# Edges counted coarse then fine during the load of x, the slice weights' product moved to the joining stage, and the first edge loads moved between tiles

## The chip, the cores and the metric

The kernel runs on one core of a Trainium2 chip: TensorE (matmul), VectorE, ScalarE, GpSimd and SyncE run side by side and are tied by semaphores; 16 DMA engines move data. The metric is the device time of one execution in microseconds, here the median of several runs.

## The reference, cut to what matters

One graph layer on 6250 nodes of 256 features with 200000 edges sorted by destination, three parts that add up:

```python
xn = _layernorm(x)                              # plus, below: x itself
h = (xn @ W).reshape(n, 8, 32)                  # graph attention over edges and self loops
alpha = leaky_relu(a_src[src] + a_dst[dst], 0.2)
coef = softmax of alpha over the edges of one dst
out = segment_sum(h[src] * coef, dst)
Q, K = elu(q) + 1, elu(k) + 1                   # linear attention on xn, then an MLP ("mix")
KV = einsum(K, v); Z = 1 / (Q . K.sum()); msg = Q . KV * Z
x = x + out + bias + mix
...
slice_weights = softmax((x_mid @ W_slice + b_slice) / clip(temperature, 0.1, 5.0))
x = x + (tokens per slice, attention among them, spread back by slice_weights) @ W_out
```

In the last part x_mid is layernorm(x) @ W_x + b_x, so the product of W_x and W_slice over the temperature can be formed once, as a matrix `wc` and a row `bc`; they depend on weights only.

## The kernel before, in words

The program has four blocks one after the other, with a barrier between them: `prologue`, `edges_and_mix`, `continued`, `slices`. Each engine runs its own list of instructions in the order in which the code is written; waits are on semaphores by count.

**prologue** works on 50 tiles of 125 nodes. All of x is loaded into `acc`, 12 tiles first and 38 later. `pipeline` writes each engine's loop: per round it calls the engine's steps in the order given, with some steps one or two tiles ahead; `head` rounds of two tiles are written out, with a function `between` called after each tile, then follows a hardware loop. Per tile VectorE takes statistics (`stats`, tile t+2), normalises (`normed`, t+1), forms the keys (`keys`, t: min(exp, 1) + relu), counts (`counted`) and adds the logits of self loops (`self_logits`). ScalarE turns variances into factors (`deviations`, t+2), takes exp, relu and values from PSUM (`keys_values`, t), copies the transposed tile `xnT` (t+1) and the projections (`projected`, t). TensorE forms keys and values (`pA_K`), the projection `h` (`pA_H`), the transposes of the next tile, and the sum of keys times values. GpSimd adds x and xn for later (`residual`), and after the first seven tiles it also writes out the edge records (`edge_records`: source, destination, start of a node, penalties) for the DRAM tables `rec`, `pen`, `dsti_d`. SyncE stores xnT, h and the self rows of each tile, and then gives the buffer of xnT free (`xnT_free`).

The **count**: for each of the 51 window borders (multiples of 125 in the destinations) VectorE compares all edges, 125x1600, with the border and adds up, one border per tile. After the loop the counts become, by small products on TensorE and steps on VectorE, the **schedule**: `sched`, `wbase` and `wbneg` hold for each of 832 groups of 256 edges where it starts and to which window it belongs. Then VectorE splits `ad_all` into three bf16 parts, builds the block-diagonal matrices `kvd` and `ksd` of keys and values with sixteen operations on 32x32 blocks, scales half of `w1`, and TensorE and VectorE form `wc` and `bc` from W_x and W_slice in turns.

**edges_and_mix** runs over 104 batches of 8 groups. SyncE reads eight offsets from `sched` into registers (`offsets`) and loads the batch's records, destinations (broadcast to 125 partitions) and penalties (`edge_loads`); before the loop it does so for batches 0 and 1. GpSimd gathers the rows of h with 16 indirect DMAs per batch into `ring`, as soon as the records are there (`rec_in`). ScalarE reads the windows of a batch in two halves of four values.

**continued** joins nodes that lie across groups: SyncE loads the rows of continued nodes, GpSimd gathers the nodes' own rows, VectorE takes running maxima and weighs them, TensorE sums them in seven blocks, and GpSimd scatters seven blocks of totals. **slices** uses `wc` and `bc`.

Of the kernel before, what the change touches and what calls it, by code (L numbers as in the profile page):

```python
# [5 lines left out]
I32 = mybir.dt.int32  # L6
# [7 lines left out]
H, C = 8, 32  # L14
# [29 lines left out]
def program(nc, x, src, dst, gnn_W, att_src, att_dst, gnn_bias, Wq, Wk, Wv, Wm, W1, W2, g1, b1, g2, b2,  # L44
# [20 lines left out]
    def sem(ctx, name):  # L65
        return ctx.enter_context(nc.semaphore(name))
# [12 lines left out]
    with top:  # L79
# [20 lines left out]

        apart = sem(top, "apart")

# [13 lines left out]
        edges_and_mix(nc, sb, ps, sem, linker, locals())  # L116
        continued(nc, sb, ps, sem, linker, locals())
# [27 lines left out]
def prologue(nc, sb, ps, sem, linker, v):  # L145
# [8 lines left out]
    wq, wm, w1, w2, rows, bias1, wc, bc, kvd, ksd, ad3 = (v[k] for k in "wq wm w1 w2 rows bias1 wc bc kvd ksd ad3".split())  # L154
    with ExitStack() as ctx:
        wkv = sb(ctx, "wkv", [128, KD, 2 * D])
# [29 lines left out]
        junk = sb(ctx, "junk", [P, HALF], mybir.dt.bfloat16)  # L186
        cnt = sb(ctx, "cnt", [P, W1C])
        cdiff = sb(ctx, "cdiff", [P, W1C])
# [7 lines left out]
        cols = sb(ctx, "cols", [W1C, 6])  # L196
# [9 lines left out]
        wx = sb(ctx, "wx", [128, KD, INNER])  # L206
        wsl = sb(ctx, "wsl", [128, 128])
        bxc = sb(ctx, "bxc", [128, 4])
        brow = sb(ctx, "brow", [1, INNER])
        bsl = sb(ctx, "bsl", [1, FD])  # L210
        tmp1 = sb(ctx, "tmp1", [1, FH])
        itemp = sb(ctx, "itemp", [128, FH])
# [47 lines left out]
        cnt_ready = sem(ctx, "cnt_ready")  # L260
# [3 lines left out]
        dve_w = sem(ctx, "weight_steps")  # L264
# [4 lines left out]
        def _(sp):  # L269
# [24 lines left out]
            pipeline(sp, 2, [(1, store), (0, free)])  # L294
# [8 lines left out]
        def _(pool):  # L303
# [25 lines left out]
                            pattern=[[1, W1C]], channel_multiplier=-1).then_inc(consts, 1)  # L329
            link(g.memset(big50[:], 0.0))  # L330
# [5 lines left out]
            g.memset(ad_all[:, NT, :], 0.0)  # L336
            g.memset(wsl[:], 0.0).then_inc(consts, 1)
# [13 lines left out]
            pool.wait_ge(dstf_ready, 1)  # L351
            pool.wait_ge(rows_in, 64)
# [18 lines left out]
            def edge_records(n):  # L371
# [6 lines left out]
                elif n == 2:  # L378
                    g.tensor_copy(recs[:, :, 0], src_i[:])
# [14 lines left out]
        def _(act):  # L394
# [16 lines left out]
            with nc.allow_non_contiguous_dma(reason="a few columns"):  # L411
                load(vcols[:, 0, :], v["g1"].rearrange("(k p) -> p k", p=128))
                load(vcols[:, 1, :], v["b1"].rearrange("(k p) -> p k", p=128))
                load(bxc[:], v["b_x"].rearrange("(k p) -> p k", p=128))
            load(wx[:], v["W_x"].rearrange("(k p) n -> p k n", p=128))
            act.wait_ge(consts, 13)
            load(wsl[0:FD, 0:FD], v["W_slice"])
            load(wsl[FD:, FD:], v["W_slice"])
            load(bsl[:], v["b_slice"].rearrange("(a n) -> a n", a=1))
            load(itemp[:], v["temperature"].rearrange("a h b c -> (a h b c)").partition_broadcast(128))  # L420
            act.wait_ge(setup, 1)
# [28 lines left out]
            pipeline(act, 2, [(2, deviations), (0, keys_values), (1, transposed), (0, projected)])  # L450

        @block.vector
        def _(dve):
            d = nc.vector
            link = linker(dve, dve_chain)
            dve.wait_ge(weights_in, 48)
# [9 lines left out]
            d.memset(zeros[:], 0.0)  # L466
            d.memset(kvd[:], 0.0)
            d.memset(ksd[:], 0.0)
            d.memset(vst[:, :, :, 128], 1.0).then_inc(setup, 1)
            dve.wait_ge(x_in, 32)  # L470
            dve.wait_ge(dstf_ready, 1)
            dve.wait_ge(consts, 13)

            def count(w):

                d.tensor_scalar(junk[:], dst_f[:, 1:], thr[:, bass.ds(w, 1)], 0.0, ALU.is_lt, ALU.add,
                                accum_out=cnt[:, bass.ds(w, 1)]).then_inc(cnt_ready, 1)
# [25 lines left out]
            def counted(t, q, u):  # L503
                dve.wait_ge(cnt_ready, t + 1)
                count(t)
            d.memset(junk[:], 0.0).then_inc(cnt_ready, 1)

            def late_x(n):
                if n == XH - 3:
                    dve.wait_ge(weights_in, 80)  # L510
            pipeline(dve, 2, [(1, normed), (2, stats), (0, keys), (0, counted), (0, self_logits)], (XH - 2) // 2, late_x)
            dve.wait_ge(pro_out, 96)
            dve.wait_ge(cnt_ready, NT + 1)
            count(NT)
            dve.wait_ge(cnt_ready, NT + 2)
            link(d.memset(cdiff[:, NT:], 0.0))
            d.tensor_tensor(cdiff[:, 0:NT], cnt[:, 1:], cnt[:, 0:NT], ALU.subtract).then_inc(dve_s, 1)
            dve.wait_ge(pe_s, 1)
            link(d.tensor_copy(cols[:, 0:2], psS[0:W1C, 0:2]))
            d.tensor_scalar(kjunk[:], iota_k[:], cols[:, 1:2], 0.0, ALU.is_lt, ALU.add, accum_out=cols[:, 2:3]).then_inc(dve_s, 1)  # L520
            dve.wait_ge(dve_s, 2)
            dve.wait_ge(pe_s, 2)
            link(d.tensor_copy(cols[:, 3:4], psS[0:W1C, 2:3]))
# [60 lines left out]
        def _(pe):  # L584
# [43 lines left out]
            for c in range(2):  # L628
                q = slice(c * (NG // 2), (c + 1) * (NG // 2))
                if c:  # L630
                    pe.wait_ge(dve_s, 4)
# [1167 lines left out]
```

## Time and profile before

| | us |
|---|---|
| three runs, median (lowest to highest) | 3028.43 (3026.73 to 3033.75) |
| the profiled execution, own time | 3032.05 |
| its span | 3030.0 |
| TensorE busy, share of the span | 2219.8, 73% |
| VectorE | 2091.1, 69% |
| ScalarE | 1625.7, 54% |
| GpSimd | 1992.9, 66% |

Times in the rows are counted from the start of the span. The busy share is a mean over four stages with different limits, so a stage is read by itself: first the busy times of a stretch, then who waits for whom there, then the instructions in order of time. In the rows PE is TensorE, PEld its weight loads, DVE VectorE, ACT ScalarE, POOL GpSimd, SP SyncE; a q behind a name is the engine's instruction queue, where DMA issues stand. What a wait is put down to is the last semaphore that came.

### The profile page before, as it was taken

The numbers are of one execution on the slowest core, as the hardware profiler recorded it, in microseconds if no ns is written. First come the engines' busy times: TensorE is split into PE (matmuls) and PEld (weight loads), VectorE is DVE, ScalarE is ACT, GpSimd is POOL, SyncE is SP. The second block draws the span as 40 slices with busy tenths as digits, with TensorE's granted clock in tenths as the row PEclk, the third lists the DMA queues.
The fourth block names the chain that finished last, engine by engine and source line by source line (L and its number), as shares of the span: only waits on it lengthen the run. The fifth ranks groups of instructions, "written<-read, shape, count | busy, mean of one in ns | idle before, by whom it ended". The sixth has DMA issues, their size and how long they took to land. (4 is left out here: it accounts for less than half of the span.)

```text
span 3030.0 us, 61722 instructions
## 1 busy us (share of the span) xinstructions
PE 2219.8 (73%) x10014; PEld 1550.4 (51%) x10014; DVE 2091.1 (69%) x4726; ACT 1625.7 (54%) x4994; POOL 1992.9 (66%) x2148
## 2 busy tenths in 40 slices
PE   2677557777777777777777877777777776588979
PEld 1344235555555555555555555555555554255558
DVE  2666557777777777777677777777676776588834
ACT  1344155666656666666666666666566663265600
POOL 4544177777777777777777777777777775577600
PEclk8899678888998888988988898888898897699969
DMA  8433176666666666666666666666666674333227
GB/s 189 131 104 103 43 151 140 149 141 146 146 146 140 146 141 145 138 146 144 141 146 147 140 149 147 144 143 140 142 149 139 145 139 95 97 102 100 78 56 204
DMA packets 415021, 403.94 MB, mean 133 GB/s; under 512 B 166842, under 2 KB 357677, under 8 KB 414594
## 3 DMA queue, kind: packets, MB, share of 16 engines
q0 software_dynamic: 83728, 239.39, 36.0%
q1 hardware_dynamic: 311360, 138.18, 18.7%
q10 hardware_dynamic: 19630, 23.82, 2.5%
q14 instruction: 294, 2.40, 0.2%
q8 instruction: 9, 0.15, 0.0%
HBM read 342.68 MB, written 58.47 MB: 132 GB/s over the span
## 5 line engine op out<-in xcount | busy, mean ns | idle before, releaser
L807 POOL DMA_INDIRECT ring<-h_tab,recb x1664 | 1624.1, 976 | 598.6 <-issue 475.8
L851 PE MATMUL pB_P<-ring,oh 128*126 128x273 f32 x3328 | 1027.1, 454 | 159.7 <-DVE ring L1182 112.8
L851 PEld LDWEIGHTS pB_P<-ring,oh 128*126 128x126 f32 x3328 | 695.5, 218 | 380.8 <-issue 159.0
L1182 DVE TENSOR_TENSOR ring<-ring,pB_C 128x1024 f32<-128x1024 f32 x416 | 504.0, 1212 | 30.1 <-ACT pB_C L1019 29.9
L973 ACT ACTIVATE part<-pB_P 126x273 f32<-126x273 f32 x832 | 320.7, 396 | 265.0 <-PE pB_P L851 247.8
L1104 DVE TENSOR_TENSOR acc<-acc,part 125x273 f32 x836 | 369.1, 442 | 130.5 <-ACT part L973 69.2
L958 ACT ACTIVATE away<-dstb,nodes 125x256 bf16<-125x256 int16 x832 | 353.1, 495 | 20.2 <-DMA dstb<-dsti_d 10.8
L1091 DVE TENSOR_TENSOR oh<-pB_C,dloc 128x504 f32<-128x504 f32 x416 | 280.0, 674 | 0.0
L963 ACT ACTIVATE ohT<-away,epsc 125x1024 bf16<-125x1024 bf16 x208 | 237.0, 1140 | 3.8 <-issue 3.8
L994 ACT ACTIVATE asc<-ring 128x128 f32<-128x128 f32 x104 | 33.2, 319 | 251.2 <-DMA ring<-h_tab,recb 237.3
L1147 DVE SCALAR_TENSOR_TENSOR qq<-qex,qrl 128x250 f32<-128x250 f32 x50 | 21.2, 424 | 201.0 <-ACT qrl L1011 201.0
L841 PE MATMUL pB_T<-ident,asc 128*64 128x128 f32 x208 | 41.4, 282 | 152.2 <-ACT asc L994 150.3
L882 PE MATMUL pB_M<-qq,kvd 128*128 128x125 f32 x200 | 48.2, 379 | 139.2 <-DVE qq L1147 139.2
L602 PE MATMUL pA_K<-wkv,xnT 128*125 128x512 f32 x200 | 106.5, 658 | 21.0 <-ACT xnT L432 21.0
L1706 PE MATMUL pC_K<-xnc,sw 125*128 125x257 f32 x400 | 99.3, 392 | 26.6 <-POOL sw L1506 26.6
L895 PE MATMUL pB_M<-w,msgT 128*125 128x512 f32 x200 | 103.1, 640 | 21.1 <-ACT msgT L1017 21.1
L359 POOL TENSOR_TENSOR xpx<-acc,xn 125x256 f32<-125x256 f32 x50 | 34.2, 684 | 123.2 <-DVE xn L490 114.1
L1135 DVE TENSOR_REDUCE ad_e<-pB_E 128x128 f32<-128x384 f32 x104 | 56.8, 546 | 83.9 <-issue 72.6
L841 PEld LDWEIGHTS pB_T<-ident,asc 128*64 128x64 f32 x208 | 18.1, 111 | 183.9 <-issue 177.2
L1139 DVE TENSOR_TENSOR_SCAN scf<-penb,pB_T 64x256 f32<-64x256 f32 x104 | 70.2, 675 | 58.5 <-PE pB_T L841 57.1
L882 PEld LDWEIGHTS pB_M<-qq,kvd 128*128 128x128 f32 x200 | 36.2, 256 | 143.8 <-DVE qq L1147 143.6
L1706 PEld LDWEIGHTS pC_K<-xnc,sw 125*128 125x128 f32 x400 | 74.5, 192 | 68.5 <-POOL sw L1506 54.3
(365 smaller groups left out, 3983.9 us busy)
## 6 DMA issues: line engine op xcount, KB each, us to landing
dstb<-dsti_d SPq DMA_DIRECT2D x832, 62.5 KB
ring<-h_tab,recb POOLq DMA_INDIRECT x1664
recb<-rec SPq DMA_DIRECT2D x832, 4.0 KB
penb<-pen SPq DMA_DIRECT2D x832, 8.0 KB
swT_d<-swT ACTq DMA_DIRECT2D x50, 250.0 KB, 2.4
swT<-swT_d SPq DMA_DIRECT2D x50, 250.0 KB, 2.9
node_d<-srow SPq DMA_DIRECT2D x50, 132.8 KB
ownc<-node_d SPq DMA_DIRECT2D x50, 132.8 KB
```

The costliest lines, as they stand in the source:

```text
L602: last = t.matmul(psH[1][0:P, :], xnT[:, u, k * P:(k + 1) * P], wkv[:, k, :], start=(k == 0), stop=(k == KD - 1))
L807: pool.indirect_dma_start(out=ring[u][:, g * T + t, 0:ROW], out_offset=None, in_=h_tab[:, :], in_offset=bass.IndirectOffsetOnAxis(ap=recs[ ...
L851: last = t_.matmul(psP[BANK[g]][0:P1, 0:MW], oh[u][:, g * T + t, :], ring[u][:, g * T + t, :], start=(t == 0), stop=(t == T - 1))
L882: la = t_.matmul(M1[:, o:o + P], w[:, m, :], qq[:, m * P:(m + 1) * P], start=True, stop=True)
L895: la = t_.matmul(M0[0:P, :], n1T[:, c * P:(c + 1) * P], w1[:, KD + c, :], start=False, stop=(c == KD - 1))
L958: la = s.activation(away[:, g, :], dstb[u][:, g, :], ACT.Abs, bias=nodes[:, g:g + 1])
L963: s.activation(ohT[:, c * BT // 2:(c + 1) * BT // 2, :].rearrange("p (g t) q -> p g t q", t=T), away[:, c * BH:(c + 1) * BH, :].rearrange( ...
L973: s.activation(part[:, g, :], psP[BANK[g]][0:P1, 0:MW], ACT.Copy).then_inc(S["part_saved"], 1)
L1091: d.tensor_tensor(oh[u][:, q, :], psC[:, 384:384 + P1].unsqueeze(1).broadcast_to([128, 4, P1]), dloc[:].rearrange("p g t -> p (g t)")[:, q ...
L1104: d.tensor_tensor(a, a, part[0:P, i % B, :], ALU.add).then_inc(S["part_added"], 1)
L1182: d.tensor_tensor(messages(u, q), messages(u, q), psC[:, 256 + 4 * i * H:256 + 4 * (i + 1) * H].rearrange("p (t h) -> p t h", h=H).unsquee ...
L1706: t_.matmul(psK[j][:, 0:TW], sw[u][:, j * 128:(j + 1) * 128], xn[u][:], start=False, stop=False)
```

## The change

**Counting.** Before anything else VectorE compares every 40th destination (the first of each block of 40, 125x40) with all 51 borders in one operation (`low`, 125x2040), and reduces to counts of blocks. TensorE sums these over partitions; GpSimd gathers the 51 blocks of 40 destinations in which the borders lie (`blk_i`), and VectorE counts within them. The per-tile `counted` is gone. The schedule's steps follow: the first half ahead of the first tile's statistics, the last part in two halves, `schedule(0)` and `schedule(1)`, behind tiles 0 and 1 on TensorE and VectorE. GpSimd waits for the schedule (`sched_ready`) before it writes the records of the third round, because they share room.

**First edge loads.** The buffers of batches 0 and 1 and their semaphores are now allocated outside, and SyncE issues the loads in the prologue, behind tiles 12 to 19: two offsets and six loads per tile. Its loop has 20 tiles written out instead of none.

**Slice weights.** Loads, transposes, products and scaling for `wc` and `bc` stand in `continued`, between the joining steps of SyncE, TensorE and VectorE.

**Diagonals.** `kvd` and `ksd` are each one operation with a mask `diag`. **ScalarE's order** in a tile changes: `deviations` goes from first to last.

```diff
@@ prologue, SyncE
-            pipeline(sp, 2, [(1, store), (0, free)])
+            def first_loads(n):
+                if n < 12:
+                    return
+                b, g = (n - 12) // 4, (n - 12) % 4 * 2
+                if n == 12:
+                    sp.wait_ge(sched_ready, 1)
+                    sp.wait_ge(pro_out, 96)
+                    sp.sem_inc(apart, 1)
+                e0s = nc.values_load_multi_w_load_instructions(sched[0:1, 0, B + b * B + g:B + b * B + g + 2], engines=(sp.engine,), min_val=0, max_val=E)[1]
+                for i, e0 in enumerate(e0s):
+                    sp.dma_start(v["recs_b"][b][:, g + i, :], rec[bass.ds(e0, GE), :].rearrange("(p t) f -> p (t f)", t=T)).then_inc(v["rec_in"][b], 16)
+                    sp.dma_start(v["dst_b"][b][:, g + i, :], dsti_d[bass.ds(e0, GE)].partition_broadcast(P)).then_inc(v["dst_in"][b], 16)
+                    sp.dma_start(v["pens_b"][b][(g + i) * H:(g + i + 1) * H, :], pen[bass.ds(e0, GE + 1)].partition_broadcast(H)).then_inc(v["pen_in"][b], 16)
+            pipeline(sp, 2, [(1, store), (0, free)], 10, first_loads)
@@ GpSimd
+            pool.wait_ge(idx_ready, 1)
+            pool.indirect_dma_start(out=blk_i[:], out_offset=None, in_=dst.rearrange("(n j) -> n j", j=BK),
+                                    in_offset=bass.IndirectOffsetOnAxis(ap=bidx[:, 0:1], axis=0)).then_inc(blocks_in, 16)
...
                 elif n == 2:
+                    pool.wait_ge(sched_ready, 1)
                     g.tensor_copy(recs[:, :, 0], src_i[:])
@@ ScalarE
-            pipeline(act, 2, [(2, deviations), (0, keys_values), (1, transposed), (0, projected)])
+            pipeline(act, 2, [(0, keys_values), (1, transposed), (0, projected), (2, deviations)])
@@ VectorE
+            dve.wait_ge(dstf_ready, 1)
+            dve.wait_ge(consts, 13)
+            link(d.tensor_tensor(low, dst_f[:, 1::BK].unsqueeze(1).broadcast_to([P, W1C, BK]), thr[:].unsqueeze(2).broadcast_to([P, W1C, BK]), ALU.is_lt))
+            d.tensor_reduce(cnt[:], low, axis=X, op=ALU.add).then_inc(dve_s, 1)
...
+            dve.wait_ge(blocks_in, 16)
+            link(d.tensor_copy(blk_f[:], blk_i[:]))
+            link(d.tensor_scalar(bjunk[:], blk_f[:], thr_w[:], 0.0, ALU.is_lt, ALU.add, accum_out=cols[:, 7:8]))
+            link(d.scalar_tensor_tensor(cols[:, 0:1], cols[:, 6:7], float(BK), cols[:, 7:8], ALU.mult, ALU.add))
...
-            pipeline(dve, 2, [(1, normed), (2, stats), (0, keys), (0, counted), (0, self_logits)], (XH - 2) // 2, late_x)
+            pipeline(dve, 2, [(1, normed), (2, stats), (0, keys), (0, self_logits)], (XH - 2) // 2, late_x)
...
-            for m in range(KD):
-                for i in range(4):
-                    q = slice(32 * i, 32 * i + 32)
-                    d.tensor_scalar(kvd[q, m, q], kvs[q, m, q], 1.0 / N, None, ALU.mult)
-                    d.tensor_scalar(ksd[q, m, q], ones[q, 0:32], kvs[q, m, 128:129], None, ALU.mult)
+            d.scalar_tensor_tensor(kvd[:], kvs[:, :, 0:128], 1.0 / N, diag[:].unsqueeze(1).broadcast_to([128, KD, 128]), ALU.mult, ALU.mult)
+            d.tensor_tensor(ksd[:], diag[:].unsqueeze(1).broadcast_to([128, KD, 128]), kvs[:, :, 128:129].broadcast_to([128, KD, 128]), ALU.mult)
@@ edges_and_mix, SyncE
             for u in range(2):
-                edge_loads(u, u)
                 sp.dma_start(xm[u][:], xnT_d[u, :, :]).then_inc(xm_in[u], 16)
@@ continued, VectorE behind the running maxima, and ahead of the totals
+            dve.wait_ge(late_in, 16 * 6)
+            d.tensor_scalar(itemp[:], itemp[:], 0.1, 5.0, ALU.max, ALU.min).then_inc(dve_i, 1)
+            for k in range(KD):
+                dve.wait_ge(pe_w, 1 + k)
+                d.tensor_copy(wxT[:, :, k * 128:(k + 1) * 128], psX[:, :].rearrange("p (j n) -> p j n", j=4)).then_inc(dve_w, 1)
...
```

How the lists of instructions change is shown at three places. VectorE in one tile of the written-out rounds, before (nb to xn normalise, st and mv are statistics, kk the keys, cnt the count, srow the logits):

```order
L487 SCALAR_TENSOR_TENSOR nb<-mv,rstd 125x1
L490 TENSOR_SCALAR xn<-acc,rstd,nb 125x256
L480 BN_STATS st<-acc 125x6
L483 BN_AGGR mv<-st 125x2
L495 SCALAR_TENSOR_TENSOR kk<-kex,krl 125x256
L476 TENSOR_SCALAR junk,cnt<-dst_f,thr 125x1600
L499 TENSOR_TENSOR srow<-hst 125x8
L501 SCALAR_TENSOR_TENSOR srow<-srow 125x8
```

The same engine in tile 0 of the change, with the schedule's first half behind it:

```order
L544 SCALAR_TENSOR_TENSOR nb<-mv,rstd 125x1
L547 TENSOR_SCALAR xn<-acc,rstd,nb 125x256
L537 BN_STATS st<-acc 125x6
L540 BN_AGGR mv<-st 125x2
L552 SCALAR_TENSOR_TENSOR kk<-kex,krl 125x256
L556 TENSOR_TENSOR srow<-hst 125x8
L558 SCALAR_TENSOR_TENSOR srow<-srow 125x8
L524 CAST sched<-pA_R 1x416
L525 TENSOR_SCALAR wbase<-pA_X 128x416
L526 TENSOR_SCALAR wbneg<-pA_X,pcol 128x416
L527 SCALAR_TENSOR_TENSOR recs<-iota_g,pA_S 1x416
```

The count over 125x1600 is gone from between keys and logits; in tiles 0 and 1 alone four schedule operations stand behind the logits.

SyncE at the barrier, before: the last stores, the two branches into the next block, and the reading of eight offsets ahead of the first record load:

```order
L296 DMA xnT_d<-xnT 128x250 x2
L155 UNCONDITIONAL_BRANCH
L756 UNCONDITIONAL_BRANCH
L759 TENSOR_LOAD sched
L759 ISA x16
L765 ISA
L765 DMA recb<-rec 128x8
```

SyncE in the change, behind the stores of tile 12 (the first of two groups):

```order
L293 DMA xnT_d<-xnT 128x250
L297 DMA h_tab<-hst 125x264
L299 DMA node_d<-srow 125x272
L311 TENSOR_LOAD sched
L311 ISA x4
L313 ISA
L313 DMA recb<-rec 128x8
L314 REGISTER_ALU
L314 DMA dstb<-dsti_d 125x256
L315 DMA penb<-pen 8x257
```

The loads went from behind the barrier to between the stores of tiles, and each reading is of two values instead of eight.

VectorE behind the tile loop, before (the first ten of 54 rows up to the barrier):

```order
L516 MEMSET cdiff 125x1
L517 TENSOR_TENSOR cdiff<-cnt 125x50
L519 COPY cols<-pA_S 51x2
L520 TENSOR_SCALAR recs,cols<-iota_k,cols 51x782
L523 COPY cols<-pA_S 51x1
L524 SCALAR_TENSOR_TENSOR cols<-cols,big 51x1
L525 TENSOR_SCALAR recs<-iota_g,cols 51x832
L526 TENSOR_SCALAR recs<-iota_g,cols 51x832
L527 SCALAR_TENSOR_TENSOR cols<-cols 51x1
L528 TENSOR_TENSOR recs<-recs 51x832
```

The same place in the change, the last rows up to the barrier:

```order
L573 TENSOR_TENSOR adr<-adr,ad 125x400
L571 CAST ad<-adr 125x50x8
L577 COPY kvs<-pA_M 128x258
L578 SCALAR_TENSOR_TENSOR kvd<-kvs,diag 128x256
L579 TENSOR_TENSOR ksd<-diag,kvs 128x256
L583 COPY bias<-pA_W 128x4
L585 TENSOR_SCALAR w<-w,vcols 128x512 x2
L165 UNCONDITIONAL_BRANCH
```

Eleven instructions are left between the loop and the barrier; the schedule and the slice weights' product are no longer among them.

## Rows read from the trace of the kernel before

**Rows 1.** The page: its span; groups of instructions (busy, mean ns, idle).
```profile
span 3030.0 us, 61722 instructions
...
L807 POOL DMA_INDIRECT ring<-h_tab,recb x1664 | 1624.1, 976 | 598.6 <-issue 475.8
```

**Rows 2.** Busy time by stretches: length, each engine (instructions), clock, DMA share, GB/s.
```profile
160.00:180.00 20.00, 14.48 (x56) 8.75 (x56) 14.06 (x36) 8.66 (x37) 9.69 (x17) 1.00 0.35 103
...
328.60:348.60 20.00, 10.70 (x21) 2.96 (x22) 9.03 (x21) 0.00 (x0) 0.00 (x0) 0.50 0.06 17
...
348.60:355.80 7.20, 0.47 (x3) 0.07 (x1) 6.68 (x30) 0.00 (x0) 0.00 (x0) 0.50 0.00 0
```

**Rows 3.** Waits from 130 to 320 us: total, times, longest.
```profile
ACT lnv L425 <- DVE mv L483: 102.8, 37, 3.1
```

**Rows 4.** Timeline, steady and last tiles: start, length, engine, line, operation [idle before].
```profile
126.70 0.42 DVE L490 TENSOR_SCALAR xn<-acc,rstd,nb 125x256 f32 x1 [0.17 <-DVE nb L487]
...
316.64 0.42 DVE L495 SCALAR_TENSOR_TENSOR kk<-kex,krl 125x256 f32<-125x256 f32 x1 [1.14 <-ACT krl L437]
...
316.99 1.87 DVE L476 TENSOR_SCALAR_CACHE_REDUCE junk<-dst_f,thr 125x1600 bf16<-125x1600 f32 x1
...
317.67 1.88 PE L602 MATMUL pA_K<-wkv,xnT 128*125 128x512 f32 x4
...
319.36 0.41 DVE L490 TENSOR_SCALAR xn<-acc,rstd,nb 125x256 f32<-125x256 f32 x1
...
319.98 0.73 POOL L359 TENSOR_TENSOR xpx<-acc,xn 125x256 f32<-125x256 f32 x1 [2.01 <-DVE xn L490]
...
320.28 0.70 DVE L495 SCALAR_TENSOR_TENSOR kk<-kex,krl 125x256 f32<-125x256 f32 x1 [0.51 <-ACT krl L437]
...
321.59 1.88 PE L602 MATMUL pA_K<-wkv,xnT 128*125 128x512 f32 x4
```

**Rows 5.** Timeline, end of the first stage.
```profile
326.53 0.17 DVE L501 SCALAR_TENSOR_TENSOR srow<-srow 125x8 f32<-125x8 f32 x1
...
327.10 0.83 SPq L296 DMA_DIRECT2D xnT_d<-xnT  x2
...
367.84 0.69 DVE L581 COPY bc<-pA_W 125x512 f32<-125x512 f32 x1 [2.22 <-PE pA_W L651]
...
369.76 1.28 ACT L930 ACT_TABLE_LOAD   x1 [44.60 <-PEq L115]
```

**Rows 6.** Waits of SyncE's queue over the span.
```profile
SPq L300 <- DMA xnT_d<-xnT: 4.0, 1, 4.0
```

**Rows 7.** Timeline, first loads and gathers of the edge stage.
```profile
372.76 4.46 SPq L765 DMA_DIRECT2D recb<-rec  x8
...
372.98 0.07 DVE L1121 MEMSET first<- 1x8 f32 x1
...
375.91 1.00 ACT L950 ACTIVATE adst<-ad 125x24 bf16 x8 [4.86 <-issue]
...
379.48 1.06 POOL L807 DMA_INDIRECT ring<-h_tab,recb  x1 [56.72 <-DMA recb<-rec]
...
383.61 0.29 SPq L768 DMA_DIRECT2D penb<-pen  x1
...
383.95 0.37 SPq L772 DMA_DIRECT2D xm<-xnT_d  x1
...
387.31 3.97 SPq L765 DMA_DIRECT2D recb<-rec  x8
```

**Rows 8.** Timeline, the stall at the start and GpSimd's record copies.
```profile
65.35 0.38 ACT L432 ACTIVATE xnT<-pA_T 128x250 f32<-128x250 f32 x1 [16.51 <-SPq L293]
...
70.28 3.07 DVE L495 SCALAR_TENSOR_TENSOR kk<-kex,krl 125x256 f32<-125x256 f32 x1 [2.34 <-ACT krl L437]
```

**Rows 9.** Timeline of the joining stage.
```profile
2584.69 0.22 DVE L1365 TENSOR_TENSOR total<-pL_B,own 128x56 f32<-128x56 f32 x1 [3.16 <-DMA own<-node_d,gidx]
...
2593.68 1.04 POOL L1295 DMA_INDIRECT node_d<-total,sidx  x1 [0.17 <-issue]
```

More of the change, by code:

```diff
@@ L153, in prologue @@
     dsti_d, node_d = v["dsti_d"], v["node_d"]
[L154 removed]
+    wq, wm, w1, w2, rows, bias1, kvd, ksd, ad3 = (v[k] for k in "wq wm w1 w2 rows bias1 kvd ksd ad3".split())
+    BK = 40
     with ExitStack() as ctx:
[L156 removed]
+        wkv = v["wc"]
         kex = sb(ctx, "kex", [P, D])
@@ L512, in _ @@
[L512 to L520, printed above, removed]
@@ L1256, in continued @@
         fm = sb(ctx, "fm", [128, 2, J, H])
+        wx = sb(ctx, "wx", [128, KD, INNER])
+        wxT = sb(ctx, "wxT", [128, 4, D])
+        wsl = sb(ctx, "wsl", [128, 128])
+        bxc = sb(ctx, "bxc", [128, 4])
+        brow = sb(ctx, "brow", [1, INNER])
+        bsl = sb(ctx, "bsl", [1, FD])
+        itemp = sb(ctx, "itemp", [128, FH])
+        psX = ps(ctx, "pL_X")
+        psY = ps(ctx, "pL_Y")
+        late_in, pe_w, dve_w, dve_i = (sem(ctx, "l_" + n) for n in ("late_in", "pe_w", "dve_w", "dve_i"))
         psA = ps(ctx, "pL_A")
@@ L1311, in _ @@
             la.then_inc(pe_l, 1)
+            pe.wait_ge(late_in, 16 * 6)
+            for k in range(KD):
+                if k:
+                    pe.wait_ge(dve_w, 2)
+                for j in range(4):
+                    la = t_.transpose(psX[:, j * 128:(j + 1) * 128], wx[:, k, j * 128:(j + 1) * 128], ident[:])
+                la.then_inc(pe_w, 1)
             pe.wait_ge(dve_l, 11)
@@ L1315, in _, with slice_weights, slice_bias @@
             la.then_inc(pe_l, 1)
+            def slice_weights(k):
+                pe.wait_ge(dve_w, 3 + k)
+                for j in range(4):
+                    la = t_.matmul(psY[:, j * 128:(j + 1) * 128], wxT[:, j, k * 128:(k + 1) * 128], wsl[:], start=True, stop=True)
+                la.then_inc(pe_w, 1)
+            def slice_bias(i):
+                if i == 0:
+                    for j in range(4):
+                        la = t_.matmul(psX[0:1, j * 128:(j + 1) * 128], bxc[:, j:j + 1], wsl[:], start=True, stop=True)
+                    la.then_inc(pe_w, 1)
+                else:
+                    pe.wait_ge(dve_w, 5)
+                    t_.matmul(psX[0:P, :], ones[0:1, 0:P], brow[:], start=True, stop=True).then_inc(pe_w, 1)
+            slice_weights(0)
+            slice_bias(0)
             for j in range(J):
```

224 lines of the change are left out of this document (112 added, 112 removed).

## The prediction

> **What bounds the kernel now.** The profiled execution took 3032.05 us: its span of 3030.0 [rows 1] and 2.05 us around it. The median of the three runs, 3028.43, is 3.6 lower; the sum below is made against 3032.05 and the 3.6 are taken off at the end. A difference of 0.2%, some 6 us, is about what a measurement of this kernel can tell from none.
>
> I read the busy time by stretches first. The kernel has four stages with a barrier between them: tiles of x (0 to 370 us), edges (370 to 2567), joining (2567 to 2605), slices. The change touches the first, the first 30 us of the second, and the third. In the steady tiles nothing is full, VectorE 14.06 us of 20 and TensorE 14.48 at full clock; between 328.60 and 355.80 the clock stands at half (1.2 GHz), ScalarE and GpSimd do nothing and the load on the DMA engines is all but gone [rows 2]. So I read the waits of the steady tiles next: ScalarE waits 102.8 us in 37 waits for the tile's statistics on VectorE [rows 3]. The ring is thus VectorE's: normalise, statistics, ScalarE's part, keys, count, logits, normalise. The timeline gives its period: the normalisation starts at 126.70 in one tile and at 319.36 in the last, 38 intervals later, 5.07 us each [rows 4]. Last I read the timeline around the barrier.
>
> **The end of the tile stage.** The last tile's logits on VectorE start at 326.53; ScalarE begins the next stage at 369.76: 43.1 us after they end [rows 5]. Of these the schedule takes 20.0 and what stays there 7.2 [rows 2], the product of the slice weights most of the last 14, up to the copy that ends at 368.53; the barrier takes 1.2. The change takes schedule and product away. Of the 7.2, sixteen small mask operations become two on 128x256; one like them, the keys on 125x256, takes 0.42 [rows 4], so VectorE needs between 5 and 7.2 us, and I take 5.4. What is late next is the store queue: its last two stores go out at 327.10 for 0.83, and it then waits 4.0 for one of them to land [rows 5, 6], to 331.9, that is 5.2 after the logits. So 5.5 with the barrier's 1.2 take the place of 43.1: **-36.4**, between -34.5 and -37.
>
> **The first edge loads.** GpSimd's first gather starts at 379.48, having waited for the records, which SyncE issues from 372.76 on [rows 7]. Now they lie in SBUF when the barrier falls, and the gather can start at about 370.1. GpSimd then issues gathers back to back, so all that follows moves with it: **-9.4**, between -8 and -10. What is late next would be ScalarE's copies of the logits at 375.91 [rows 7] and the one-hot work behind them, some 7 us; the sixteen gathers of the first batch need 16 x (0.976 + about 0.3 of issue), 20 us [rows 1], so they cover it.
>
> **The steady tiles.** The count, 1.87 us on VectorE [rows 4], stands in the ring and goes. What is late next is TensorE's ring: key product, ScalarE's exponential, keys on VectorE, sums, next key product. The last interval of the loop shows it alone, as no further tile's statistics are due: product at 317.67, next at 321.59, 3.92 us, though a count still ran [rows 4]. ScalarE's new order, the deviations behind the projections, takes that step out of the keys' way in every tile, as it is out of the way there. From below, 3.64: the keys took 0.70 in that interval and 0.42 in the tile before [rows 4]; TensorE's own busy time, 14.48 in some 4 tiles [rows 2], also gives 3.6. From above, 5.07, if another ring of that length exists. I take 3.9, the row nearest to the new order: 38 x 1.17 = 44.5 less.
>
> Against it stand the loads that SyncE now issues in tiles 12 to 19, six in each and two values read from the table. The 24 of one batch take from 372.76 to 383.90, 0.46 each, 2.8 for six [rows 7]. Reading values costs time: SyncE's eight between 384.32 and 387.31, 3.0; ScalarE's two times four between 373.05 and 375.91, 1.43 each [rows 7]. That is some 0.37 per value; two cost between 0.75 and, if all of it were fixed, 3.0, and I take 0.8, because four cost half of eight. By the Trainium skill (Runtime: NRT & Kernel Launch, Instruction fetch mechanics) a register load costs about 200 ns even in bulk; two would cost 0.4 as an estimate, and the sum would be 3 us lower; the trace's own price is the higher one. With three stores of 0.42 [rows 5] SyncE needs 1.3 + 2.8 + 0.8 = 4.9 us in such a tile. It stands in the ring, since it gives the buffer of the transposed tile free: 8 x 1.0, less some 2 for the two buffers, 6 us given back. Loop: **-38.5**, between -15 and -55.
>
> **The start.** Here the schedule goes: a coarse count (two operations on 125x2040, about 2.4 us each, an estimate from the count's 1.87 for 1600 elements [rows 4]), a gather of 51 blocks by GpSimd, and 5 us of small steps, all ahead of the first statistics; then two halves with some 7 us each in tiles 0 and 1. Nothing like the gather's round trip in this traffic is in the rows; by other transfers 3 to 10 us. Cover: the tiles stall anyhow until 65.35, where ScalarE has waited 16.51 for a store behind the load of x [rows 8]. Only the last half's copies on VectorE, 3 us, stand behind that point; 0.56 MB of loads (by their shapes) that leave the stage and ten counts work the other way. I take **0**, between -4 and +10. From there to tile 10 GpSimd's records and their write set the pace, as before: a 3 us copy holds the keys on VectorE to 3.07 [rows 8].
>
> **The joining stage.** VectorE waits 3.16 us for the gathered rows until 2584.69 [rows 9]; the transposes and copies put before it (two copies and one round trip to TensorE, 3 us behind the scans) just fit. The product and bias delay the blocks by some 2 us, and three operations of 0.7 stand ahead of the totals; but GpSimd is busy scaling until its first scatter at 2593.68 [rows 9], and the seven scatters then run 1.27 apart. **+0.5**, between 0 and +3 where that cover fails.
>
> Sum: -36.4 - 9.4 - 38.5 + 0 + 0.5 = -83.8. 3032.05 less 83.8 is 2948.3, less 3.6 is 2944.7; I say **2945**.
>
> **Rivals.**
> The tiles keep another ring. If the stores' landing or the free buffers hold the tile at 4.6, the loop gives 38 x 0.47 = 18 instead of 38.5: about 2966. For it: SyncE waits for each store to land before it frees a buffer. Against: in the waits of the steady tiles no DMA stands. Chance 0.15.
>
> VectorE's keys wait for GpSimd. At 319.98 GpSimd's addition ran 0.73 and the keys that began at 320.28 took 0.70 [rows 4]; in the new order normalise, GpSimd's additions and keys fall together in each tile. If each waits out a whole addition, the tile takes 3.64 + 0.73 = 4.4, and 30 tiles give back 15: 2960. The Trainium skill (SBUF — State Buffer, SBUF: two separate sides) calls the port that the two share an exclusive lock for a whole instruction; by that rule this is what two SBUF inputs on VectorE meet, and the 3.07 of [rows 8] agrees. Chance 0.15.
>
> SyncE's loads cost more: a fixed price of 3.0 per reading gives 7.1 per tile, 8 x 3.2 less 2 instead of 6: 2962. Chance 0.10.
>
> More is gained: 3.64 per tile, loads hidden in slack, the start 4 earlier: 2925. Chance 0.08.
>
> The change does not do what it says: the table is late (a round trip of tens of us for the block gather), and GpSimd, which waits for it before it writes the records, shifts the stage by 30: 2975. Against: the wait is for 8 KB. Chance 0.04.
>
> Slower: the gathers' price. 1664 gathers at 0.976 us with 0.3 of issue [rows 1] set the edge stage's pace. Its batches now start in another phase, with the records there early, and if more gathers meet VectorE's operations, each may cost more. From 0.050 us more per gather, 1664 x 0.050 = 84, all is lost; at 0.06 the time is 2945 + 100 = 3045. Against: the order on each engine in that stage is the same, and a batch is tied to the one before by waits, so the phase should return within a few batches. Chance 0.03.
>
> **How the numbers follow.** The forecast has 0.45 and its own range 2933 to 2960; four rivals between 2960 and 2975 have 0.44 together, the better one 0.08, the slow one 0.03. Each of them is uncertain by some 10 us, as the bounds of its terms are. From 2924 to 2974 the range reaches to all but the slow one, and leaves out the far halves of the cases at its ends, 2 in 10 with the slow case. Faster 0.96, within 0.2% 0.01, slower 0.03.
>
> **What would show it.** Interval of the key product in tiles 21 to 47: 3.9; in 12 to 19: 4.9, with SyncE late. From the last logits to ScalarE's table load: below 7. First gather within 0.5 us of that. Normalisation of tile 10 still near 121. Joining stage no longer than 38.5. Gathers at 0.976. I am wrong if the tile stays above 4.5, or if the first stall ends much after 70.

## The result, and the profile after

The changed kernel takes **2979.0 us** (median of four runs, 2977.0 to 2980.5) against 3027.6 for the kernel before on the same chip (four runs, 3026.2 to 3033.8): a ratio of 0.9834, 95% interval 0.9821 to 0.9847. That is 48.5 us less, where the prediction had 83.8 off its profile, and 5 us above the range. The page after, its span and its first group, which answer to [rows 1]:

```profile
span 2977.1 us, 61407 instructions
...
L793 POOL DMA_INDIRECT ring<-h_tab,recb x1664 | 1634.8, 982 | 553.5 <-issue 470.5
```

The gathers now cost 982 ns each instead of 976; that will matter. To see where the rest went I cut both profiles at marks that each has: the keys (min(exp, 1) + relu, VectorE's `kk`) of tile 12 and of tile 49, the last, and the first and last gather of messages. The keys after, from VectorE's timeline, tiles 12, 23 and 49:

```profile
135.82 0.42 DVE L552 SCALAR_TENSOR_TENSOR kk<-kex,krl 125x256 f32<-125x256 f32 x1 [0.26 <-ACT krl L457]
...
205.52 0.43 DVE L552 SCALAR_TENSOR_TENSOR kk<-kex,krl 125x256 f32<-125x256 f32 x1 [0.41 <-ACT krl L457]
...
307.80 0.43 DVE L552 SCALAR_TENSOR_TENSOR kk<-kex,krl 125x256 f32<-125x256 f32 x1 [2.16 <-ACT krl L457]
```

The same three in the kernel before:

```profile
139.82 0.43 DVE L495 SCALAR_TENSOR_TENSOR kk<-kex,krl 125x256 f32<-125x256 f32 x1 [1.14 <-ACT krl L437]
...
195.25 0.43 DVE L495 SCALAR_TENSOR_TENSOR kk<-kex,krl 125x256 f32<-125x256 f32 x1 [1.14 <-ACT krl L437]
...
324.20 0.42 DVE L495 SCALAR_TENSOR_TENSOR kk<-kex,krl 125x256 f32<-125x256 f32 x1 [1.13 <-ACT krl L437]
```

The gathers' own line (shortest, median and longest in ns; first and last start), before and then after:

```profile
L807 POOL DMA_INDIRECT ring<-h_tab,recb x1664: 941/949/1387, 379.5 to 2544.5; - x185
```
```profile
L793 POOL DMA_INDIRECT ring<-h_tab,recb x1664: 947/953/1405, 317.1 to 2492.9; - x185
```

| stretch | before, us | after, us | difference | predicted |
|---|---|---|---|---|
| start to keys of tile 12 | 139.8 | 135.8 | -4.0 | 0 |
| keys of tile 12 to keys of tile 49 | 184.4 | 172.0 | **-12.4** | **-38.5** |
| keys of tile 49 to first gather | 55.3 | 9.3 | -46.0 | -36.4 - 9.4 = -45.8 |
| first to last gather | 2165.0 | 2175.8 | **+10.8** | **0** |
| last gather to end | 485.5 | 484.2 | -1.3 | +0.5 |
| sum (spans) | 3030.0 | 2977.1 | -52.9 | -83.8 |

Two stretches missed, the steady tiles by 26 us and the edge stage by 11. The second stretch has two halves. From tile 23 on, 26 intervals take 307.80 - 205.52 = 102.3 us, **3.93 each**, as forecast. The eleven from tile 12 to 23 take 69.7, where the kernel before took 55.4. SyncE's timeline shows what it does there (start, length of the issues):

```profile
151.24 0.36 SPq L299 DMA_DIRECT2D node_d<-srow  x1
154.81 0.38 SPq L313 DMA_DIRECT2D recb<-rec  x1
...
157.14 0.29 SPq L315 DMA_DIRECT2D penb<-pen  x1
157.48 0.37 SPq L293 DMA_DIRECT2D xnT_d<-xnT  x1
157.90 0.32 SPq L297 DMA_DIRECT2D h_tab<-hst  x1
158.27 0.41 SPq L299 DMA_DIRECT2D node_d<-srow  x1
162.14 0.38 SPq L313 DMA_DIRECT2D recb<-rec  x1
```

Between the last store of a tile (node_d, done at 151.60) and the first load (154.81) lie 3.2 us in which SyncE issues nothing: it reads the two offsets (3.1 in the mean of the eight tiles). Then six loads take 2.6 and three stores 1.2; the tile takes 162.14 - 154.81 = 7.3 us. Who waits, from 140 to 200 us (total, times, longest), ScalarE's view and TensorE's:

```profile
ACT xnT L452 <- SPq L301: 24.5, 8, 4.5
...
PE pA_K L622 <- ACT xnT L452: 18.2, 8, 3.4
```

L301 is the step by which SyncE gives the buffer of the transposed tile free, behind the stores: SyncE bounds these tiles, and TensorE waits through ScalarE. The windows of the two halves (as [rows 2]) show the same: in the first VectorE is busy 16.5 us of 57.6 and TensorE's granted clock is 0.86, in the second it is 1.00.

```profile
140.59:198.20 57.61, 38.09 (x118) 21.65 (x118) 16.50 (x60) 19.32 (x76) 19.60 (x34) 0.86 0.34 97
205.52:307.80 102.28, 93.89 (x365) 56.63 (x363) 52.92 (x176) 60.15 (x233) 61.25 (x103) 1.00 0.46 133
```

The end of the stage came nearly as planned. From the last logits on, where the table load and the first gather stood at 369.76 and 379.48 before [rows 5, 7]:

```profile
309.00 0.17 DVE L558 SCALAR_TENSOR_TENSOR srow<-srow 125x8 f32<-125x8 f32 x1
...
316.07 1.28 ACT L916 ACT_TABLE_LOAD   x1 [7.30 <-PEq L123]
...
317.07 1.05 POOL L793 DMA_INDIRECT ring<-h_tab,recb  x1 [11.57 <-PEq L840]
318.43 0.98 POOL L793 DMA_INDIRECT ring<-h_tab,recb  x1 [0.30 <-issue]
```

### The profile page after: what moved, and what is told of

Same layout as the page of the kernel before. It is cut to its first block and busy times, and to the rows that moved or that the text cites. A ratio compares the mean times of both kernels' runs of the same rounds, so it can differ in the third digit from the quotient of the medians.

```text
span 2977.1 us, 61407 instructions
## 1 busy us (share of the span) xinstructions
PE 2232.2 (75%) x10014; PEld 1560.2 (52%) x10014; DVE 2028.5 (68%) x4619; ACT 1630.7 (55%) x4994; POOL 2002.2 (67%) x2149
## 5 line engine op out<-in xcount | busy, mean ns | idle before, releaser
L827 PE MATMUL pB_T<-ident,asc 128*64 128x128 f32 x208 | 42.9, 291 | 150.4 <-ACT asc L980 150.4
L622 PE MATMUL pA_K<-wc,xnT 128*125 128x512 f32 x200 | 113.6, 697 | 23.4 <-ACT xnT L452 23.3
L936 ACT ACTIVATE adst<-ad 125x24 bf16 x832 | 105.9, 206 | 11.0 <-issue 8.2
L878 PE MATMUL pB_M<-w,xm 128*125 128x512 f32 x200 | 110.2, 680 | 0.0
L1759 PEld LDWEIGHTS pC_K<-xnc,sw 125*128 125x128 f32 x400 | 73.4, 189 | 68.5 <-POOL sw L1559 55.4
```

Source lines behind the costliest of these rows:

```text
L622: last = t.matmul(psH[1][0:P, :], xnT[:, u, k * P:(k + 1) * P], wkv[:, k, :], start=(k == 0), stop=(k == KD - 1))
L878: t_.matmul(M0[0:P, :], xm[j][:, c * P:(c + 1) * P], w1[:, c, :], start=(c == 0), stop=False)
L936: la = s.activation(adst[:, g, :], ad3[:, bass.ds(w[g], 1), :, :].rearrange("p a c h -> p (a c h)"), ACT.Copy)
L1759: t_.matmul(psK[j][:, 0:TW], sw[u][:, j * 128:(j + 1) * 128], xn[u][:], start=False, stop=False)
```

## The experiments

Theory for the tiles: **reading**, a fixed price of some 3.2 us each time SyncE reads offsets. Rival: **loads**, the 48 loads and their traffic. For the edge stage: the price belongs to the **program** (and to which part?), or to the **chip or profile**. Times are medians; a ratio is against the kernel before on the same chip, with its 95% interval. In the diffs `values` stands for the long name of the function that reads offsets into registers.

**before_again**, no edit. 

> The kernel before, unchanged, for its edge stage on another profile. In the traces at hand the first to the last gather of messages take 2165.0 us before and 2175.8 after the change, 1664 gathers at 976 and 982 ns, the commonest one 949 and 953 ns. Theory 'program': the price belongs to the kernel, so here again 949 ns for the commonest, 976 in the mean, 2165 us. Theory 'chip or profile': the price varies from one profile to the next; then the commonest is 953 or some other value here and the stretch moves with it by 1664 times the difference, up to 2176 us.

```profile
L807 POOL DMA_INDIRECT ring<-h_tab,recb x1664: 940/946/1337, 377.1 to 2541.0; - x185
```

946 ns and 2164 us, on the chip on which the next three kernels, with the change, show 953. The price goes with the program.

**e1_one_reading.**
```diff
-  e0s = values(sched[0:1, 0, B + b*B + g : B + b*B + g + 2])
+  if g == 0:
+      got[:] = values(sched[0:1, 0, B + b*B : B + b*B + B])
+  e0s = got[g:g + 2]
```


> SyncE reads the eight offsets of a batch at once (in tiles 12 and 16) instead of two in each of tiles 12 to 19; loads as in the changed kernel. Theory 'reading': each reading behind the three stores costs SyncE some 3.2 us whatever the number of values; two readings of eight cost 2 x 4.4 = 8.8 instead of 8 x 3.2 = 25.6, so some 16 us less: about 2963 us, and the keys of tile 12 to those of tile 23 take 53 us instead of 69.7. Theory 'loads': the 48 loads themselves and their traffic slow these tiles; then it stays at 2979 us and 69.7 us.

2966.1 us (ratio 0.9801, 0.9780 to 0.9822). Keys of tile 12 at 139.02, of tile 23 at 194.66: 55.6 us instead of 69.7. The same loads with two readings are 14 us shorter: **reading**.

**e2_split.** The readings stay in tiles 12 to 19; the loads move to tiles 20 to 27.
```diff
+  if n < 20:
+      got.append(values(sched[0:1, 0, B + b*B + g : B + b*B + g + 2]))
+      return
+  e0s = got[n - 20]
...
```


> Readings of two values stay in tiles 12 to 19, the loads that use them move to tiles 20 to 27. Theory 'reading': a tile with the reading alone takes 1.3 for three stores + 3.2 = 4.5 us on SyncE, one with six loads alone 1.3 + 2.8 = 4.1; against 3.9 without either that gives back 8 x 0.6 + 8 x 0.2 = 6 us instead of 27: about 2958 us. Theory 'loads': tiles 12 to 19 run at 3.9 and tiles 20 to 27 at 7; the total stays at 2979.

2966.0 us (0.9797, 0.9775 to 0.9818). Keys of tiles 12, 23 and 49:

```profile
138.53 0.69 DVE L558 SCALAR_TENSOR_TENSOR kk<-kex,krl 125x256 f32<-125x256 f32 x1 [0.76 <-ACT krl L463]
...
181.62 0.97 DVE L558 SCALAR_TENSOR_TENSOR kk<-kex,krl 125x256 f32<-125x256 f32 x1 [0.47 <-ACT krl L463]
...
290.37 0.42 DVE L558 SCALAR_TENSOR_TENSOR kk<-kex,krl 125x256 f32<-125x256 f32 x1 [2.12 <-ACT krl L463]
```

The whole stretch takes 151.8, as expected in the sum, 20 us less than in the change; the parts came out otherwise. With readings alone the tile takes 43.1 / 11 = 3.92 us, no longer than without them, where 4.5 was expected. With the loads the last 26 intervals take 108.8 instead of 102.3, 6.5 more, where eight times 0.2 was expected. So a reading alone costs these tiles nothing and the loads alone some 6 us; both in the same tile, on one queue, cost 26. The total fell by 13 only; the gathers took 2187 us in the profiled run, which was the longest of the four.

**e3_reading_behind_loads.** The values for the next tile are read after this tile's loads, ahead of its stores.
```diff
+  if n < 19:
+      b, g = (n - 11) // 4, (n - 11) % 4 * 2
+      got[:] = values(sched[0:1, 0, B + b*B + g : B + b*B + g + 2])
...
```


> The two values for a tile's loads are read one tile earlier, right behind that tile's six loads and ahead of its stores, instead of right behind the stores. Theory 'what stands ahead': the reading waits for the stores issued just before it; behind loads of a few descriptors it takes 0.7 + 0.6 us as in the edge stage; the tile takes 1.3 + 2.8 + 1.3 = 5.4 us instead of 7.3, so some 15 us less: about 2964. Theory 'fixed price': a reading costs 3.2 wherever it stands in this stage: 2979.

```profile
151.62 0.39 SPq L293 DMA_DIRECT2D xnT_d<-xnT  x1
...
155.40 0.29 SPq L318 DMA_DIRECT2D penb<-pen  x1
157.03 0.38 SPq L293 DMA_DIRECT2D xnT_d<-xnT  x1
```

The tile takes 5.41 us, as **what stands ahead** had it, and the gap around a reading 1.3 instead of 3.2. Keys of tile 12 to 23: 57.2 us. The total, 2976.2 (0.9829, 0.9805 to 0.9852), is 12 above what that theory had and cannot be told from the change: the start was 5.6 us later in its profile, and the gathers took 2180.7 us. The trace's records of SyncE's register loads (not counted as busy on the page; this is the load itself, the checks of the values come on top) say it directly:

```
kernel, place                               values  number  us of one
changed, behind the stores                  2       8       1.61 to 2.99, mean 2.29
e1_one_reading, behind the stores           8       2       2.20, 2.66
e3_reading_behind_loads, behind the stores  2       1       2.14
e3_reading_behind_loads, behind the loads   2       7       0.73 to 0.87
before, in the edge stage                   8       104     0.69 to 1.94, median 0.69
```

In e2_split, with no loads near, the eight readings behind the stores take 1.85 to 2.49, so the loads' traffic is not what makes them long. The checks come to some 0.25 us a value: in the kernel before, from 384.35 on, eight values take 0.73 for the load and 2.0 for the checks.

**f1_gather128.** The block gather is widened from 51 to 128 rows.
```diff
-  blk_i = sb(ctx, "blk_i", [W1C, BK], I32)
-  bidx = sb(ctx, "bidx", [W1C, 1], I32)
+  blk_i = sb(ctx, "blk_i", [128, BK], I32)
+  bidx = sb(ctx, "bidx", [128, 1], I32)
...
```


> The changed kernel with its block gather widened from 51 to 128 rows (the other 77 fetch block 0, unused). The commonest gather of messages took 949 and 946 ns in two profiles of the kernel before, 953 in four profiles with the change, and so did the seven gathers of the joining stage (947 or 946 against 953 or 954). Theory 'rows': the one gather of 51 rows, the only one that isn't of 128, makes every later one 4 to 7 ns dearer; then the commonest is back at 946 to 949 here, the stretch of the gathers some 2165 us instead of 2176, the total about 2969. Theory 'layout': other tiles' places or other semaphores do it; then 953 and 2979 stay.

```profile
L794 POOL DMA_INDIRECT ring<-h_tab,recb x1664: 941/949/1386, 316.9 to 2478.4; - x185
```

949 ns, 2161.5 us, and 2963.4 us in all (0.9783, 0.9762 to 0.9805): 77 unused rows take 15.6 us off the change's time. **Rows**.

**f2_before_gather51.** The reverse: the kernel before with one useless gather of 51 rows at its start.
```diff
+  pool.indirect_dma_start(out=blk_i[:], out_offset=None, in_=dst.rearrange("(n j) -> n j", j=40),
+                          in_offset=bass.IndirectOffsetOnAxis(ap=bidx[:, 0:1], axis=0))
...
```


> The kernel before with a useless gather of 51 rows (block 0 each) added on GpSimd where the change has its block gather; nothing else. Theory 'rows': the commonest gather of messages rises from 946 or 949 to 953 ns, their stretch from 2164 to some 2172 to 2175 us, the total from 3027 to about 3037 us. Theory 'layout': 946 to 949 ns, 2164 us and 3027 us stay.

```profile
L814 POOL DMA_INDIRECT ring<-h_tab,recb x1664: 948/957/1402, 378.9 to 2561.8; - x185
```

3036.5 us, slower than before by a ratio of 1.0036 (1.0026 to 1.0046); the stretch took 2183 us, in a profiled run 11 us above the median. One gather whose rows nothing uses costs 10 us.

**f3_spread128.** Both mended: one group of loads a tile, two readings in all, 128 rows.
```diff
-  b, g = (n - 12) // 4, (n - 12) % 4 * 2
+  b, g = (n - 12) // 8, (n - 12) % 8
...
-  pipeline(sp, 2, [(1, store), (0, free)], 10, first_loads)
+  pipeline(sp, 2, [(1, store), (0, free)], 14, first_loads)
```


> The changed kernel with one group of first edge loads in each of tiles 12 to 27 (three issues), all eight offsets of a batch read at once, those of the second batch behind loads instead of stores, and the block gather of 128 rows. Theory 'reading': SyncE then needs 1.3 + 1.4 = 2.7 us a tile but for two tiles with a reading, so the ring of 3.93 holds nearly everywhere; keys of tile 12 to those of tile 49 take 146 to 150 us instead of 172: 2979 - 24 = 2955, and with the gathers back at 946 to 949 ns ('rows') 2944. Theory 'loads': 172 us stay, 2979, or 2969 with 'rows'.

```profile
139.28 0.69 DVE L557 SCALAR_TENSOR_TENSOR kk<-kex,krl 125x256 f32<-125x256 f32 x1 [0.76 <-ACT krl L461]
...
287.46 0.42 DVE L557 SCALAR_TENSOR_TENSOR kk<-kex,krl 125x256 f32<-125x256 f32 x1 [1.89 <-ACT krl L461]
```

**2946.4 us** (0.9733, 0.9715 to 0.9751), faster than both kernels. Tile 12 to 49: 148.2 us; gathers at 946 ns, 2164.1 us.

**e4_loads_behind.** The first loads go back behind the barrier.
```diff
-  pipeline(sp, 2, [(1, store), (0, free)], 10, first_loads)
+  pipeline(sp, 2, [(1, store), (0, free)])
...
   for u in range(2):
+      edge_loads(u, u)
```


> The changed kernel with the first edge loads back behind the barrier, as before the change; the rest stays. By the prediction's terms: tiles without the loads run at 3.93 to the end, so keys of tile 12 to those of tile 49 take 146 us instead of 172; the first gather comes 9.4 us later after the barrier (17.5 us instead of 8.1 behind the last logits). So 2979 - 26 + 9 = 2962: the part, as it stands in the change, costs more than it gives. Theory 'traffic': the tiles are slow there for another reason and stay at 172 us; then 2988. If the loads ahead of the barrier or their tiles' use set the gathers' price of 953 ns, that falls to 946 to 949 here.

2965.3 us (0.9793, 0.9773 to 0.9814). Tile 12 to 49 takes 145.8; keys of tile 49 to the first gather 17.2 instead of 9.3, so that part is worth 8 us at the barrier (9.4 expected). As the change placed it, it cost 26 to win 8; spread as in f3 it costs 2.4. The gathers stay at 953: the loads have no part in their price.

**g1_gather64** (the block gather of f1 with 64 rows) and **g2_gather51_77** (51 rows and then 77, together 128).
```diff
-  blk_i = sb(ctx, "blk_i", [W1C, BK], I32)
+  blk_i = sb(ctx, "blk_i", [64, BK], I32)
...
+  blk2_i = sb(ctx, "blk2_i", [77, BK], I32)
+  pool.indirect_dma_start(out=blk2_i[:], out_offset=None, in_=dst.rearrange("(n j) -> n j", j=BK),
+                          in_offset=bass.IndirectOffsetOnAxis(ap=bidx2[:, 0:1], axis=0))
...
```


> The changed kernel with a block gather of 64 rows instead of 51. The later gathers' commonest price was 953 ns behind one of 51 rows and 946 to 949 behind none or one of 128. Theory 'position': what counts is that the rows of all earlier gathers add up to a multiple of 128 (the size of the later ones); then 64 leaves them off it as 51 does: 952 to 957 ns and 2979 us stay. Theory 'odd share': what counts is that 51 does not divide evenly among the 16 DMA engines; 64 does, so 946 to 949 ns, the stretch of gathers near 2164 us and the total near 2966.

> The changed kernel with the block gather of 51 rows kept and a useless one of 77 rows (block 0) behind it, 128 together. Theories 'position' and 'odd share': the later gathers stand again as without the first, commonest 946 to 949 ns, stretch near 2164 us, total near 2966. Theory 'once and for good': a gather of another size than 128 changes the price of all that follow whatever comes after it; then 953 ns and 2979 us or a little more.

```profile
L794 POOL DMA_INDIRECT ring<-h_tab,recb x1664: 940/947/1397, 315.6 to 2481.6; - x185
```
```profile
L800 POOL DMA_INDIRECT ring<-h_tab,recb x1664: 947/953/1404, 316.1 to 2492.0; - x185
```

64 rows: 947 ns and 2966.6 us (0.9791, 0.9771 to 0.9812). 51 + 77: 953 ns and 2983.6 us (0.9855, 0.9835 to 0.9875). So **position** falls. **Odd share** holds for 64 but not for the pair, and **once and for good** holds for the pair but not for 64: together, a gather of 51 rows does it, and what follows does not undo it. Whether 77 alone would do it, or another size, was not tried. Over 14 profiles there is no overlap: seven with no other size than 64 or 128 have stretches of 2161.5 to 2166.0 us, seven with a gather of 51 rows 2172.8 to 2187.4.

**g3_old_act_order** (f3 with ScalarE's old order) and **g4_before_new_act_order** (the kernel before with the new order and its count). The diff is that of g3; g4 has it the other way round.
```diff
-  pipeline(act, 2, [(0, keys_values), (1, transposed), (0, projected), (2, deviations)])
+  pipeline(act, 2, [(2, deviations), (0, keys_values), (1, transposed), (0, projected)])
```


> The spread version (loads over tiles 12 to 27, block gather of 128 rows, 2946 us) with ScalarE's old order in the tiles, the deviations ahead of the keys instead of behind the projections; the count stays out. Theory 'order': that order is part of what lets the tile fall to 3.93, and without it a tile takes 4.3 to 4.9 us: keys of tile 12 to those of tile 49 take 163 to 183 us instead of 148.2 and the total is 2961 to 2981. Theory 'count alone': taking the count off VectorE is enough, the order is worth nothing: 148 us and 2946.

> The kernel before with ScalarE's new order in the tiles (deviations last) and nothing else of the change; the count stays in. Before, the keys of tile 12 to those of tile 49 take 184 us, 4.96 a tile. Theory 'order': VectorE's 1.87 us count no longer stands between the statistics and the keys; some of the 1.03 falls off, down to 4.4: 164 us, total 3007. Theory 'count alone': the count holds the tile whatever the order: 184 us and 3027, or more, up to 5.3 a tile and 3040, as the deviations now wait for the projections too.

Keys of tiles 12 and 49, g3 and then g4:

```profile
143.69 0.42 DVE L557 SCALAR_TENSOR_TENSOR kk<-kex,krl 125x256 f32<-125x256 f32 x1 [1.14 <-ACT krl L461]
...
299.62 0.42 DVE L557 SCALAR_TENSOR_TENSOR kk<-kex,krl 125x256 f32<-125x256 f32 x1 [1.98 <-ACT krl L461]
```
```profile
137.37 0.72 DVE L495 SCALAR_TENSOR_TENSOR kk<-kex,krl 125x256 f32<-125x256 f32 x1
...
287.78 0.42 DVE L495 SCALAR_TENSOR_TENSOR kk<-kex,krl 125x256 f32<-125x256 f32 x1 [1.14 <-ACT krl L437]
```

g3: 155.9 us, 2957.2 in all (0.9758, 0.9736 to 0.9780), between its two theories. g4: 150.4 us, **2988.5** in all (0.9864, 0.9844 to 0.9884), better than either theory said. The order alone takes the tile from 4.98 to 4.07 us, 150.4 / 37, with the count still there: moving one step in ScalarE's list takes 42 us off the kernel before, where the whole change took 48.5. ScalarE's wait for the tile's statistics, 102.8 us in 37 waits before [rows 3], does not occur in g4 from 130 to 280 us. Both together give 3.93. The two do not add up: from tile 12 to 49 the order alone saves 34.0 us, the count alone 28.5 (g3, loads included), both with the same loads 36.2 (f3).

## Why the prediction was wrong

**The failed step: "two cost between 0.75 and, if all of it were fixed, 3.0, and I take 0.8, because four cost half of eight."** The price has a part for the load, which does not go by value, and some 0.25 us of checks for each value. Two values cost 1.3 behind loads (e3) and some 3.2 right behind the three stores, where the change put them; the rows of the prediction show no reading behind stores. Four costing half of eight came from two different engines. So the tile took 7.3 us, not 4.9. That was the time of the rival with 7.1 and a chance of 0.10, but not its reason: the price met the upper bound because of what stood ahead, not because all of it is fixed, and that the two figures agree is luck. The 2 us allowed for two buffers did not show. At 3.93 throughout, tiles 12 to 49 would take 145.5; they took 172.0, so 26.5 was given back instead of 6.

Of the 30.9 us between the two sums in the table this step makes 20.5, the gathers' price below 10.8 and the steady tiles 5.6; start, end and joining give back 6.0. This step alone would have left the time inside the range, as f1 shows with the gathers mended (2963.4 us); so would the gathers' price without it, as e1 shows, where most of this step is gone (2966.1).

**A price that no term had: the block gather's echo.** The gather was costed by its own round trip in the start, not by what it does to 1664 later ones: +10.8 us in this profile. Four to seven ns each is 7 to 12 us; how often gathers are held up besides moves the stretch by several more from profile to profile, the mean lying between 981 and 987 ns with 51 rows and 973 and 977 without. The slower rival had a dearer gather too, by 0.06 us and from another phase of the batches; that mechanism is not what happened.

**Steady tiles: right in the interval, too large in the sum.** 3.93 was measured for 3.9. But 38 x 1.17 priced every interval of before at 5.07, and its last two were already short, 3.64 and 3.92 by the keys; 184.4 - 145.5 = 38.9 was to be had, not 44.5. The cause was told too narrowly: the count is no longer in the way once the order has changed, as g4 shows. The rival in which the keys wait for GpSimd is in the 3.93, at a third of its size. GpSimd's second addition and the keys, tiles 47 and 48:

```profile
299.56 0.73 POOL L386 TENSOR_TENSOR xpx<-xpx,rows 125x256 f32<-125x256 f32 x1
300.07 0.51 DVE L552 SCALAR_TENSOR_TENSOR kk<-kex,krl 125x256 f32<-125x256 f32 x1 [0.94 <-ACT krl L457]
...
303.58 0.73 POOL L386 TENSOR_TENSOR xpx<-xpx,rows 125x256 f32<-125x256 f32 x1
303.79 0.80 DVE L552 SCALAR_TENSOR_TENSOR kk<-kex,krl 125x256 f32<-125x256 f32 x1 [1.21 <-ACT krl L457]
```

Both keys end 0.28 or 0.29 behind the end of the addition, however long before it they began; of the 26 keys of tiles 23 to 48, 19 take longer than 0.44, and all 19 end 0.28 behind an addition. And the next keys start 3.21 to 3.35 behind the end of these, whatever their length (303.79 + 0.80 + 3.21 = 307.80), so the length does count: 3.26 + 0.67 in the mean make the 3.93. The rival charged 0.73 a tile; it came to 0.25, as the keys mostly begin when a part of the addition is done. The interval of 3.92 from which 3.9 was taken had such keys in it, of 0.70 [rows 4], so the forecast was right here with a part of the rival inside it, which it did not say.

**End of the stage and first gather: right within 1 us.** 7.07 us from the last logits to the table load against "below 7", and 1.0 from there to the gather against 0.5. By the prediction's own mark, the last logits, that is -44.9 for -45.8; the -46.0 of the table holds 1.1 more, as the last tile's count between keys and logits is gone too.

**Start: inside the bounds, wrong in the parts.** The first count took 4.12 us for 2.4, and VectorE waited 7.32 for the blocks, but the first stall ended at 62.16, before 65.35 [rows 8]. The jam fell a tile later, so the normalisation of tile 10 came at 112.13, not near 121; at tile 12 the kernel was 4.0 ahead. One profile does not price this: e1, e2, e3 and e4, which run the same code up to there, have the keys of tile 12 at 139.02, 138.53, 141.44 and 140.29 instead of 135.82, so the 0 of the forecast was about right and the -4.0 is chance.

```profile
19.27 4.12 DVE L479 TENSOR_TENSOR recs<-dst_f,thr 125x2040 f32<-125x2040 f32 x1 [19.14 <-POOL dst_f L372]
...
37.42 0.17 DVE L503 CAST blk_f<-blk_i 51x40 f32<-51x40 int32 x1 [7.32 <-DMA blk_i<-in_dst_dram,bidx]
```

**Joining: inside the bounds.** From GpSimd's first instruction to its first scatter 28.4 us instead of 26.1 [rows 9]: +2.3 for +0.5, so part of the cover failed. The other stretches behind the last gather gave it back. The first instruction before, then both after:

```profile
2567.57 0.16 POOL L1277 IOTA spare<- 128x7 f32 x1 [22.11 <-POOLq L665]
```
```profile
2514.50 0.16 POOL L1281 IOTA spare<- 128x7 f32 x1 [20.69 <-POOLq L655]
...
2542.93 1.05 POOL L1299 DMA_INDIRECT node_d<-total,sidx  x1 [0.17 <-issue]
```

f3 is the change with the two costs out, and its profile goes by the prediction's stretches: -0.5, -36.2, -46.4, -0.9 and -1.2 against the kernel before, 85.2 in sum for the 83.8. The sum comes out partly by luck: of the 5.6 that the steady tiles had too much, 3.3 is made up by loads that give back 2.7 where 6 were allowed.

## What to carry to other kernels

When work is moved into a stage with slack, add up the moved engine's own queue for one period, and price each step by a row with the same neighbours, not per element from another engine. Where a trace bounds a price by a factor of four, the upper bound multiplied by the count belongs in the forecast's own range. An operation of a new size that is off every path can still change the price of the thousand like it that follow; look at their median before looking for waits.

## What the runs showed of the hardware

A reading of offsets by SyncE costs by what it follows: 1.61 to 2.99 us for the load right behind three stores, whether of two values or eight, and 0.73 to 0.87 right behind small loads (e3; eight values took 0.83 there in f3 and 1.33 in g3). Where the last store had been issued 4.7 us before, in e4 at 293.80, it took 0.73 too. Why a store holds it up was not tried. The Trainium skill (Runtime: NRT & Kernel Launch, Instruction fetch mechanics) puts a register load at about 200 ns each, even in bulk; here the time did not go by registers: eight took 0.69, under 0.1 each, and two took 2.3 behind stores. The floor of about 600 ns that the Trainium skill has for such a load (DMA: Bandwidth & Descriptors, Latency and other measured facts) agrees with the 0.69.

Keys on VectorE that meet an addition on GpSimd end 0.28 us behind it: 19 of 26 keys in tiles 23 to 48 of the change, up to 0.97 us long instead of 0.42.

A single gather of 51 rows early in the program makes the commonest later gather of 128 rows 953 or 957 ns instead of 946 to 949, to the end of the program; one of 64 or 128 rows does not, and 77 more rows do not undo it. The reason stays open. By the Trainium skill (DMA: Bandwidth & Descriptors, Why a DMA increments its semaphore by 16 and not by 1) a transfer is split over the largest number of engines up to 16 that divides its slowest dimension on both sides; as an estimate, that is 3 for 51 rows, 11 for 77, and 16 for 64 and 128. That tells 51 from 64 and 128 as the runs do; 77 ran only behind 51, and which engines carried these gathers, no run here shows.
